# Order of the weight split, the last stack and a batch's last pair in an attention kernel

### What is the reference?

```python
att = softmax(x) * (1.0 / sqrt(1024))                 # s: side input, c: condition
adj = (s * c) * att;  adj[diagonal] = -inf
x = x + (1.0 at the top 10240 of each batch's adj.flatten(), else 0.0)
...
xn = rms_norm(x, g_norm) * (1.0 + scale) + shift      # scale, shift = c @ W_emb + b_emb
q, k, v = heads of (xn @ W_qkv);  q, k = rms_norm(q, g_q), rms_norm(k, g_k)
attn = softmax(q @ k.T * 64 ** -0.5)
o = attn @ v
x = x + o + o @ W_out
```

### What does the change do?

The third weight split on GpSimd moves behind the last low part of the pair, and the next pair's first projection waits for the rounded weights at its start and for the low ones only before its second eight matmuls. On ScalarE the exponential of the second head's key tile 1 goes ahead of the stack of tile 7. The row-maxima halves of `t` = 8 are left out there; one is placed after the `max_row` of `t` = 14, and the others follow in order up to the end of `t` = 15. In a batch's last pair the scores of key tile 1 go ahead of `max_row`, whose result lies in `pax` instead of `pst`, and the two transposes of output rows follow the values of `t` = 0 and `t` = 1.

```diff
     def row_banks(hh, alone=False):
-        return pst[:, 2:4, :] if hh else pax if alone else pst[:, 0:2, :]
+        return pax if alone else pst[:, 2:4, :] if hh else pst[:, 0:2, :]
...
     class Pool:  # pair
                 self.low(gp, 1, t - T)
-                if prep and gp + 2 < PAIRS and t in (10, 12, 14):
+                if prep and gp + 2 < PAIRS and t in (10, 12, 15):
                     self.split_w(gp + 2, (t - 10) // 2)
...
     class Scalar:  # pair
-            self.max_row(gp, par, 1)
+            self.max_row(gp, par, 1, not prep)
             if prep:
                 self.prep_tile(gp + 1, 1 - par, 0)
             self.exp(gp, 0, 1, new)
-            if not first:
+            if not first and prep:
                 self.out_rows(gp - 1, 0)
             self.exp(gp, 0, 2, new)
             if not first:
-                self.out_rows(gp - 1, 1)
+                self.out_rows(gp - 1, int(prep))
             if prep:
                 self.prep_tile(gp + 1, 1 - par, 1)
             self.exp(gp, 0, 3)
+            if not prep:
+                self.out_rows(gp - 1, 1)
...
+            self.exp(gp, 1, 1)
             if prep:
                 self.stack_tile(gp + 1, 1 - par, T - 1)
-            self.exp(gp, 1, 1)
...
     class Tensor:  # prep_tile
                 if t == 0 and gp < PAIRS:
-                    e.wait_ge(w_l, 3 * (gp + 1))
+                    e.wait_ge(w_h, 3 * (gp + 1))
...
                 m, k = n // KT, n % KT
+                if n == KT and t == 0 and gp < PAIRS:
+                    e.wait_ge(w_l, 3 * (gp + 1))
...
     class Tensor:  # pair
             if not first:
                 self.out_tokens(gp - 1, 0)
+            if not prep:
+                self.scores(gp, par, 0, 1)
             e.wait_ge(m_mx, 4 * T * (gp + 1))
...
-            self.max_row(gp, 1)
+            if not prep and before[0] is not None:
+                e.wait_ge(z_tot, before[0] + 1)
+            self.max_row(gp, 1, not prep)
             if prep:
                 self.prep_tile(gp + 1, 0, lo=12)
-            e.wait_ge(m_ev, 2 * gp + 2)
-            self.scores(gp, par, 0, 1)
-            if before[0] is not None:
-                e.wait_ge(z_tot, before[0] + 1)
-            if not first:
-                self.out_rows(gp - 1, 0)
+                e.wait_ge(m_ev, 2 * gp + 2)
+                self.scores(gp, par, 0, 1)
+                if before[0] is not None:
+                    e.wait_ge(z_tot, before[0] + 1)
+                if not first:
+                    self.out_rows(gp - 1, 0)
...
-                self.values(gp, par, t // T, t % T, half_max if t >= T else lambda: None, late)
-                if t >= T:
-                    half_max()
-                if t == 0 and not first and not prep:
-                    self.out_rows(gp - 1, 1)
+                self.values(gp, par, t // T, t % T, late, late)
+                late()
+                if t < 2 and not prep:
+                    e.wait_ge(m_ev, 2 * gp + 2)
+                    self.out_rows(gp - 1, t)
...
                     self.max_row(gp + 1, 0)
+                    half_max()
```

### What did one profiled run look like?

The page is one execution under the profiler, slowest core; times in us unless marked ns, Lnnn a source line. Parts: engine busy times, 40 slices in busy tenths (PEclk is TensorE's granted clock), DMA queues, the critical chain, the costliest instruction groups (busy, mean ns, idle before and its releaser), DMA issues.

```text
span 3653.3 us, 47316 instructions
## 1 busy us (share of the span) xinstructions
PE 3440.7 (94%) x16974; PEld 2598.5 (71%) x16983; DVE 2462.1 (67%) x3767; ACT 2022.6 (55%) x3331; POOL 2483.0 (68%) x2584
## 2 busy tenths in 40 slices
PE   4937999999999999999999999999999999999999
PEld 2425788777856788788856788888855788887854
DVE  8995777777787787788887687887787333333321
ACT  4735566665546456665645465666654466656650
POOL 2037888888747777777746677777756577777750
PEclk9966999999999999999999999999999999999999
DMA  7033223222246222222237222222225322222122
GB/s 300 1 104 123 96 102 109 104 104 102 93 156 201 98 90 108 108 88 87 76 121 236 93 93 87 87 96 109 91 100 183 109 93 93 87 89 112 60 92 93
DMA packets 163305, 399.53 MB, mean 109 GB/s; under 512 B 11848, under 2 KB 83584, under 8 KB 153216
## 3 DMA queue, kind: packets, MB, share of 16 engines
q1 hardware_dynamic: 163072, 396.52, 30.5%
HBM read 302.10 MB, written 94.37 MB: 109 GB/s over the span
## 4 chain that ended last, share of the span: by engine, by line
PE 74%; DVE 9%; POOL 8%; ACT 5%; issue 2%; DMA 1%; SPq 0%; POOLq 0%; DVEq 0%; ACTq 0%
PE pax L1466 27%; PE pst L1523 11%; PE ppv L1545 10%; PE pst L1439 7%; PE ppv L1552 5%; PE pax L1503 5%; POOL pl L532 3%; PE pst L1303 2%; PE pax L1484 2%; POOL xlo L556 1%; DVE scn L1180 1%; DVE xr L1056 1%; POOL wl L525 1%; PE ppv L1562 1%; PE pax L1574 1%
## 5 line engine op out<-in xcount | busy, mean ns | idle before, releaser
L532 POOL TENSOR_TENSOR pl<-pf,ph 128x1024 fp32r<-128x1024 f32 x512 | 1222.2, 2401 | 212.9 <-ACT pf L867 212.3
L1006 DVE TENSOR_SCALAR_CACHE_REDUCE trash<-keys,state 128x2048 uint8<-128x2048 f32 x384 | 900.0, 2344 | 10.1 <-DVE state L1018 0.3
L1224 DVE TENSOR_REDUCE mx<-pax 128x1 f32<-128x512 f32 x960 | 657.8, 691 | 166.8 <-PE pax L1503 160.8
L861 ACT ACTIVATE ph<-pst 128x1024 fp32r<-128x1024 f32 x512 | 523.3, 1022 | 276.6 <-PE pst L1523 229.4
L867 ACT ACTIVATE pf<-pst 128x1024 f32<-128x1024 f32 x512 | 522.3, 1020 | 0.4 <-DMA out_x<-pf 0.4
L1210 DVE TENSOR_REDUCE ss<-sq 128x4 f32<-128x260 f32 x256 | 108.3, 423 | 590.6 <-ACT sq L827 571.0
L620 POOL TENSOR_TENSOR rs<-ss,half 128x4 f32<-128x4 f32 x256 | 264.7, 1034 | 222.2 <-DVE ss L1210 222.2
L1466 PE MATMUL pax<-wh,xh 128*128 128x384 f32 x1920 | 394.5, 349 | 6.3 <-DVE mx L1224 4.7
L1503 PE MATMUL pax<-sA 65*128 65x512 f32 x960 | 392.2, 414 | 8.1 <-ACT sA L847 5.9
L1466 PE MATMUL pax<-wl,xh 128*128 128x384 f32 x1920 | 392.0, 341 | 0.0
L1466 PEld LDWEIGHTS pax<-wh,xh 128*128 128x128 f32 x1920 | 348.9, 194 | 32.2 <-DVE mx L1224 6.6
(11 more groups left out here) (196 smaller groups left out, 5584.6 us busy)
## 6 DMA issues: line engine op xcount, KB each, us to landing
xl<-xl_scr SPq DMA_DIRECT2D x224, 512.0 KB, 3.2
wh<-w_scr SPq DMA_DIRECT2D x24, 1536.0 KB, 6.2
wl<-w_scr SPq DMA_DIRECT2D x24, 1536.0 KB, 9.6
keys<-in_x SPq DMA_DIRECT2D x32, 512.0 KB, 5.5
xl_scr<-xlo SPq DMA_DIRECT2D x64, 256.0 KB, 3.4
wo<-wo_scr SPq DMA_DIRECT2D x4, 4096.0 KB, 13.4
pf<-out_x SPq DMA_DIRECT2D x64, 256.0 KB, 3.7
out_x<-pf SPq DMA_DIRECT2D x64, 256.0 KB, 3.1
```

The source lines that it names most:

```text
L532: e.tensor_tensor(pl[:, w % 3, :], pf[:, w % 3, :], ph[:, w % 3, :].bitcast(F32), ALU.subtract).then_inc(t_lo, 1)
L861: e.activation(ph[:, w % 3, :], src, ACT.Exp, scale=DH ** -0.5).then_inc(t_eh, 1)
L1006: e.tensor_scalar(trash[:], kv, thr_f, None, ALU.is_ge, ALU.add, accum_out=cnt[:, c:c + 1]).then_inc(z_cnt, 1)
L1224: e.tensor_reduce(mx2[:, j // T, j % T, c:c + 1], max_banks(alone, j)[:, c, :], axis=AX, op=ALU.max).then_inc(m_mx, 1)
```

### How long did it take before?

| what | before |
|---|---|
| median of three runs | 3651.9 us |
| profiled execution: its own time | 3655.21 us |
| profiled execution: span of the trace | 3653.3 us |
| granted TensorE clock, mean | 0.971 |
| PE busy | 3440.7 us (94%) |
| DVE busy | 2462.1 us (67%) |
| ACT busy | 2022.6 us (55%) |
| POOL busy | 2483.0 us (68%) |

### What did the forecast say?

TensorE was taken as the bound between batch boundaries, with only its short waits to win. The terms 10 + 2 + 4 + 8 = 24 us, taken as 19 us, gave 3633 us, within 3616 to 3648.

### What happened to the run time?

Change in run time: -1.0%.

The changed kernel takes 3614.39 us (median of four runs, 3608.76 to 3617.99) against 3652.34 us before; the ratio is 0.9898 with a 95% interval of 0.9875 to 0.9921, about 37 us faster. The span of the profiled execution falls from 3653.3 to 3614.7 us.

A forecast was written before the change was run, and what follows sets the result against it.

The forecast's parts named there:

- The weight split's term: Batch 0's six weight-splitting pairs: of TensorE's waits for the last low part, 11.2 us in all, about 10 us are won.
- The middle and the end of a pair: Each pair: exponential before the last stack, 2 us in all; row maxima filling the evicted-heads wait, some 4 us.
- A batch's last pair: Last pairs of four batches: second scores moved ahead remove a start wait, search takes most back; 2 us each, 8 us.
- The discount of 5 us for new waits: Whole kernel: some of the summed 24 us turns into other waits, so 19 us is taken.
- The feared loss of 1 us a pair by the stack's delay: Counter-case: the stack's delay holds row maxima back 1 us in each of 28 pairs, ending near 3660 us.

### Why was the prediction right in its direction and wrong in its size?

**The main cause.** The kernel became 37 us faster mainly because GpSimd no longer does a weight split of 2.41 us ahead of the last low part in six pairs of batch 0. TensorE had been idle for 1.84 to 1.87 us there, 11.2 us in all, and behind each of these six gaps its clock was granted at 0.5 for 3.4 or 6.8 us. With the split moved alone the kernel took 3625.13 us instead of 3651.53, and the six pairs that follow the gaps, in which the falls and five of the gaps lie, lost 25.3 us of 545.2. With the split left in place and each gap filled by eight useless matmuls they lost 14.7 us: so the lower clock cost more than the 11.2 us of gaps that brought it on.

**The weight split's term, 10 us for the waits, failed: it came to 25.3 us.** The waits were counted at 11.2 us and 10 us of them were expected back; with the split moved none of the six is left. What was put at nothing was the clock behind them. The forecast named a falling clock for a batch's last pair, where one line of the trace had shown slow matmuls, and did not look for it at the other starts of pairs. The number was in the trace before: six pairs of batch 0 took 88.2 to 91.8 us, the same pairs of batches 1 and 2, which split no weights, 86.6 us. That difference, about 26 us, was the ceiling of this term, and the change reached it (26.7 us, of which 1.4 us come from the other parts: with the split moved alone the six pairs take 519.9, with the whole change 518.5 us).

**The middle and the end of a pair, 2 + 4 us, was right in kind and a little large.** The exponential of key tile 1 was put ahead of the last stack, and one half of the row maxima behind the last values, ahead of the wait for the evicted heads. The exchange of the first two was nearly a draw, as argued: over the whole kernel the scores' wait for the exponential fell from 17.7 to 0.8 us and the row maxima's wait for the stack rose from 5.9 to 20.7 us. The wait for the evicted heads, 4.6 us in all before, is gone. In the 18 undisturbed pairs of batches 1 to 3 this came to 3.1 us, 0.17 us a pair.

**A batch's last pair, 8 us, was right in its sum, in part by luck.** Its second scores were moved ahead of the row of maxima. It measured 8.0 us, but not 2 us each: 2.6, 0.6, 0.7 and 4.2 us. The most came in the last batch, which has no search. In the others the search gave part back, as argued, though earlier than expected: TensorE waits 1.4 us for the first of the pair's counts, 1.40, 1.41 and 1.40 us in the three batches that search. Behind the first of these waits the clock stays up; behind the other two it falls, and those pairs take 48.7 us, against 47.1 us where it did not fall with this part of the change alone. What decides it is not shown. With this part alone the clock fell in one of the three, and the four pairs won 9.8 us.

**The discount of 5 us for new waits was not needed.** 24 us were summed and 19 us forecast; 38.6 us of span came. New waits did come, but they were already within the terms above: in batch 0's pairs the one for the stack alone, in the last pairs the one for the search. Outside them only the three boundaries came out longer, by 1.2 us, with 6.8 us more at half clock. The feared loss of 1 us a pair by the stack's delay did not come: none of the 24 pairs between a batch's first and its last is longer.

### What carries over to other kernels?

Price a TensorE gap by what the matmuls behind it cost as well: compare the lengths of like matmuls, or whole like stages, with and without the gap, before the wait's own microseconds are taken for its worth. Work that nothing near waits for should stand behind the short piece that TensorE waits for on an in-order engine. Where a gap cannot be closed, matmuls whose results are thrown away can pay for themselves: eight of them in each of six gaps of 1.84 to 1.87 us brought this kernel from 3651.5 to 3640.9 us.

### What did the runs show of the hardware?

An idle stretch of TensorE of 1.6 to 1.9 us, between stretches in which it worked almost all the time, was enough to bring the clock from 2.4 to 1.2 GHz in most cases, and the fall came 0.05 to 2.4 us after work had resumed, with the engine busy. It is not certain each time. In the kernel before, the clock fell behind all six gaps of 1.84 to 1.87 us; with only the last pair changed, behind five of six just as long; with the split put back into the changed kernel, behind four of six of 1.57 to 1.62 us. Where it fell, 3.4 or 6.8 us at half clock followed; behind the one gap of the second kernel without a fall, the next pair took 88.8 instead of 91.8 us. Of the changed kernel's three waits of 1.40, 1.41 and 1.40 us for the search, two were followed by a fall and one not. The Trainium skill, "TensorE: Matmul & The Clock Gate", "Part 1: The HAM clock gate", has it that the clock is halved by default and that activity releases it, and its table lists two states; the trace agrees with the two levels (1.00 and 0.50), and the run with the filled gaps agrees with the direction, since more matmuls there kept the clock up.

The same uncertainty shows in stretches that an edit does not touch: the boundary behind the second batch took 266.3, 264.0, 263.0 and 259.2 us in four of these kernels, with 13.7, 10.2, 3.4 and 0 us at half clock. A few microseconds between two single runs of this kernel say nothing; the kernel before itself ranged from 3643.21 to 3656.23 us.
